# Perceiver block with a mixture of experts on one core: experts' rows binned by choice and expert, sums two deep, first product turned round

## The chip, the core and the metric

The kernel runs on one core of a Trainium2 chip. The metric is device time in microseconds (us) of one execution. A core has five instruction streams that meet through semaphores: PE (matrix products and transposes through the array), DVE, ACT and POOL (elementwise work, exponentials, small sums; POOL also issues the indirect DMAs), and SP, which issues plain DMAs. SBUF and PSUM are the on-chip memories; PE writes PSUM only.

## What is computed

Three residual layers on x (64 sequences of 64 tokens, 256 wide, float32), then a mixture of experts. Cut to what matters:

```python
x = x + xattn(layernorm(x), ctx, ctx, mask)     # stage A: 16 heads over 256 context tokens
x = x + linear_attn(layernorm(x))               # stage B: features elu+1, per sequence
h = layernorm(x)
y = h + attention(layernorm(h) * ln1)           # stage C: causal, 16 heads
xf = layernorm(y) * ln2
logits = xf @ router_w                          # 8 experts
rw, sel = top_k(softmax(logits), 2); rw = rw / rw.sum()
g = gelu(xf @ w1[expert])                       # 256 -> 512
out = x + y + sum over the two choices of (g @ w2[expert]) * rw
```

## The kernel before

**Main loop.** The 4096 tokens are 32 tiles of 128 (two sequences each). Turn n works on tile n in stage A, tile n-1 in stage B and tile n-2 in stage C with its router, all interleaved. Every engine has its own hand-written order of one turn (`turn(n)` in each engine's block); `late=-1` means that a step belongs to the next tile, `late=1` to the one before. The first turns and the last ones are written out (`in_turns`, `FIRST`, `LAST`), the rest is a hardware loop. The step tables (`PE_STEPS` and so on) turn a step's name into a semaphore's value, and `GROUPS` lists PE's result groups with their PSUM banks in PE's order, from which each group knows which reader must have emptied its bank. An engine works its order strictly from the front: a wait holds all that stands behind it.

**Router.** In stage C, `d_top` picks the two best experts of each row on DVE, `d_rank` counts on PE with products of one-hot rows how many earlier rows of the tile go to each expert, and `d_place` on DVE computes each row's place in `sorted_rows`, a table in HBM of 72 blocks of 128 rows (`BLOCKS`, 64 full blocks' worth of rows plus one spare per expert). Both choices of a token go to the same 8 bins. `d_tag` and `d_send` on POOL write expert, token and gate beside the row and send it by an indirect DMA. Before the loop ACT's queue clears the table (`rows_cleared`), then loads W1 and W2 (`experts_in`), in this order.

**Folding of norms.** POOL multiplies the norm weights into the matrices once: `fold_norms` at turn FIRST["B"] and `fold_expert_norms` (W1, two instructions, line 507) at turn FIRST["C"], each at the head of POOL's turn.

**Experts.** After the main loop, 18 turns of four blocks (slots v = 0 to 3). For a block PE transposes the 128 rows (line 1026, bank G), ACT copies them to xTe, PE multiplies with W1 (line 1034: two products of 512 columns, xTe is the stationary operand, W1 is streamed from an address that depends on the expert), ACT applies gelu into `he`, PE transposes that back (line 1042, four), DVE copies it out (line 1511), PE multiplies with W2 (line 1048: four products of 256 columns), DVE scales by the gate into ye (line 1517), and POOL adds the rows to `out` by an indirect DMA that accumulates (line 626). A float32 product shows as two records in the trace, so 'x4' of line 1034 is one block, 'x8' of line 1048 is one block. SP loads a slot's next rows (`xs`) once DVE has written ye.

POOL waits for each sum before it sends the next, since a token may stand in two blocks; behind the DMA's instruction stand:

```python
                    pool.wait_ge(result_sent[v], 16 * (i + 1))
                    pool.sem_inc(*epool_.tick(v, "sent"))
```

Below are the functions that the change touches, with the lines of the profile.

Of the kernel before, what the change touches and what calls it, by code (L numbers as in the profile page):

```python
# [26 lines left out]
BLOCKS = ROWS // P + E  # L27
# [19 lines left out]
FIRST = {"A": -1, "B": 0, "C": 1}  # L47
LAST = 3
# [3 lines left out]
        -1: ["xT", "q", "k0", "S0", "v0", "mT0"],  # L52
        0: ["k1", "v1", "S1", "ST0", "au0", "mT1", "ST1", "au1", "PV0", "PV1", "aT", "w"],
# [5 lines left out]
        -1: ["xT", "qk"],  # L59
        0: ["S", "mT", "v", "ST", "PV", "aT", "w", "xT4"],  # L60
        1: ["rt", "rk"],
# [6 lines left out]
        0: ["k0", "v0", "k1", "v1", "ex00", "ex01", "ex02", "ex03", "ex10", "ex11", "ex12"],  # L68
        1: ["ex13", "aT"],
    },  # L70
    "B": {
        0: ["xT", "qk", "ek0", "v", "ek1", "eq0", "eq1", "kv", "aT"],
# [9 lines left out]
        -1: ["bn", "ag", "ve", "xn", "qB", "mx0a", "mx0b"],  # L82
        0: ["me0", "mx1a", "mx1b", "me1", "rc", "nm"],
        1: ["x1"],
# [5 lines left out]
        -1: ["bn", "ag", "ve", "xn"],  # L90
        0: ["qB", "mx", "rc", "nm", "h", "x3", "bn4", "ag4", "ve4", "xn4"],
        1: ["top", "dl", "ix", "oh", "rk", "over", "new", "cum", "skip", "ahead", "hop", "hopped", "picked",
            "pages", "pos", "unused", "g1", "g2", "gate"],
# [5 lines left out]
        -1: ["rs", "mr", "mc"],  # L99
        0: ["xb"],  # L100
    },
    "B": {
        -1: ["rs"],
        0: ["tk0", "tk1", "tq0", "tq1", "xb"],
    },
    "C": {
        -1: ["rs"],
        0: ["xc", "sum", "rs4", "cp"],
        1: ["tag", "next"],
# [7 lines left out]
GROUPS = [("C.rt", (0,), 1), ("B.xT", (2,), 0), ("C.S", (4,), 0), ("B.qk", (2,), 0), ("C.rk", (3,), 1),  # L117
          ("A.v1", (0,), 0), ("C.mT", (1,), 0), ("A.S1", (4,), 0), ("B.kp", (0, 1), 0), ("B.v", (2,), 0),
          ("C.v", (3,), 0), ("C.ST", (4,), 0), ("B.qp", (2, 3), 0), ("B.kv", (0, 1), 0), ("A.ST0", (4,), 0),
          ("C.PV", (0,), 0), ("B.ao", (1, 2), 0), ("A.mT1", (3,), 0), ("A.ST1", (4,), 0), ("A.PV0", (3,), 0),  # L120
          ("B.aT", (1,), 0), ("B.w", (1,), 0), ("A.xT", (2,), -1), ("C.aT", (0,), 0), ("A.q", (2,), -1),
          ("A.k0", (0,), -1), ("C.w", (2,), 0), ("A.v0", (1,), -1), ("A.S0", (4,), -1), ("C.xT", (0,), -1),
          ("C.qk", (2,), -1), ("A.aT", (0,), 0), ("C.xT4", (3,), 0), ("A.w", (0,), 0), ("A.mT0", (1,), -1),
          ("A.k1", (3,), -1)]

EPE_STEPS = ["xT", "up", "hT", "down"]
EACT_STEPS = ["xT", "gelu"]
EDVE_STEPS = ["hT", "y"]
# [65 lines left out]
def build(nc, x, ctxT, mask, wq, bq, wk, bk, wv, bv, wo, bo, wqkv, proj, wout, bout, ln1, wattn, wproj, ln2,  # L194
          router, w1, w2, ident_d, hmask_d, causal_d, iota_d, before_d, earlier_d, row_d, token_d, sorted_d, out):
    with ExitStack() as ctx:
# [89 lines left out]
        cum8 = sb("cum8", [P, E, E])  # L286
        sc = sb("sc", [P, 128])
        pos = sb("pos", [P, TOP], U32)
        token = sb("token", [P, 1])
        used = sb("used", [P, E])  # L290
        first = sb("first", [P, E])
        unused = sb("unused", [P, 1])
# [5 lines left out]
        he = [pTf[:, v * FF:(v + 1) * FF] for v in range(ESLOTS)]  # L298
        hTe = [pTf[:, (ESLOTS + v) * FF:(ESLOTS + v + 1) * FF].rearrange("p (f t) -> p f t", f=FB) for v in range(ESLOTS)]
        ye = [sb(f"ye{v}", [P, D]) for v in range(ESLOTS)]  # L300
# [125 lines left out]
        def _(sp):  # L426
# [206 lines left out]
        def _(pe):  # L633
# [313 lines left out]
            def turn(n):  # L947
# [3 lines left out]
                if isinstance(n, int) and n == FIRST["C"]:  # L951
                    pe.wait_ge(folded, 2 * C)
# [617 lines left out]
```

## Time and profile before

| what | value |
|---|---|
| median of 3 runs | 1895.96 us (1894.38 to 1896.67) |
| the profiled execution: its own time | 1892.39 us |
| its span, first to last instruction | 1890.1 us |
| mean granted TensorE clock | 0.961 of full speed |
| PE busy | 1708.1 us (90%) |
| DVE, ACT, POOL busy | 846.9, 621.4, 629.6 us |
| chain that ended last | PE 64%, issue 16%, DMA 10%, DVE 4%, POOL 3% |
| DMA out<-ye,where in that chain | 9% |

The profile's page gives busy times, a strip of 40 slices, the chain of waits that ended last and groups of instructions by line. The trace behind it gives the same for any stretch: windows, waits and a timeline in order of time, where "[0.46 <-DVE xnB L1287]" says how long the engine stood idle before the row and who released it. "issue" is idle time that no wait in the trace explains. Matmuls overlap, so a row's length is more than its share: the distance to the next row's start is what it costs. "PEclk" 1.00 is the 2.4 GHz level and 0.5 the 1.2 GHz level.

### The profile page before, as it was taken

The numbers are of one execution on the slowest core, as the hardware profiler recorded it, in microseconds if no ns is written. First come the engines' busy times: TensorE is split into PE (matmuls) and PEld (weight loads), VectorE is DVE, ScalarE is ACT, GpSimd is POOL, SyncE is SP. The second block draws the span as 40 slices with busy tenths as digits, with TensorE's granted clock in tenths as the row PEclk, the third lists the DMA queues.
The fourth block names the chain that finished last, engine by engine and source line by source line (L and its number), as shares of the span: only waits on it lengthen the run. The fifth ranks groups of instructions, "written<-read, shape, count | busy, mean of one in ns | idle before, by whom it ended". The sixth has DMA issues, their size and how long they took to land.

```text
span 1890.1 us, 60353 instructions
## 1 busy us (share of the span) xinstructions
PE 1708.1 (90%) x22999; PEld 1286.8 (68%) x22999; DVE 846.9 (45%) x2567; ACT 621.4 (33%) x1205; POOL 629.6 (33%) x926
## 2 busy tenths in 40 slices
PE   4479999999999999999999999999998679988895
PEld 2357777777777777777777777777777446656553
DVE  2244555555545555555555545554554312222221
ACT  1123333333333333333333333333333123333331
POOL 2152333334333333333333333333333223323333
PEclk9679999999999999999999999999999589999997
DMA  8500000100000000001000000000000023333331
GB/s 291 201 16 20 26 24 29 32 24 24 26 26 24 24 28 24 24 24 38 24 24 24 29 24 24 24 28 24 24 23 11 18 43 59 53 56 53 53 51 19
DMA packets 65457, 75.97 MB, mean 40 GB/s; under 512 B 10220, under 2 KB 62316, under 8 KB 64876
## 3 DMA queue, kind: packets, MB, share of 16 engines
q1 hardware_dynamic: 44160, 38.16, 6.9%
q0 software_dynamic: 13440, 16.93, 5.2%
q10 hardware_dynamic: 7820, 20.35, 2.9%
q8 instruction: 28, 0.46, 0.1%
q14 instruction: 9, 0.07, 0.0%
HBM read 54.30 MB, written 31.74 MB: 46 GB/s over the span
## 4 chain that ended last, share of the span: by engine, by line
PE 64%; issue 16%; DMA 10%; DVE 4%; POOL 3%; ACT 2%; POOLq 0%; SPq 0%; DVEq 0%; ACTq 0%
DMA out<-ye,where 9%; PE R L759 8%; PE R L688 5%; PE G L732 4%; PE R L671 4%; PE G L742 4%; PE R L918 4%; PE R L779 3%; PE R L678 3%; PE R L1034 3%; PE R L665 3%; PE R L1048 3%; PE R L838 2%; PE R L700 2%; PE R L808 2%
## 5 line engine op out<-in xcount | busy, mean ns | idle before, releaser
L547 POOL TENSOR_SCALAR eb<-eb 128x512 f32<-128x512 f32 x128 | 188.7, 1487 | 346.9 <-ACT eb L1143 346.8
L759 PEld LDWEIGHTS R<-vS,pT 128*64 128x64 f32 x4096 | 142.1, 139 | 115.7 <-issue 112.1
L626 POOL DMA_INDIRECT out<-ye,where x72 | 112.1, 1557 | 255.4 <-issue 227.5
L759 PE MATMUL R<-vS,pT 128*64 128x51 f32 x4096 | 173.9, 229 | 22.4 <-issue 21.3
L1122 ACT ACTIVATE pT<-G,mask_col 128x512 f32<-128x512 f32 x256 | 158.4, 687 | 77.1 <-PE G L742 77.1
L1311 DVE TENSOR_REDUCE nmA<-G 128x4 f32<-128x1024 f32 x128 | 150.8, 1220 | 62.0 <-PE G L714 62.0
L1034 PE MATMUL R<-W,xTe 128*128 x288 | 141.0, 624 | 12.7 <-ACT xTe L1222 9.9
L1048 PE MATMUL R<-W,pT 128*128 x576 | 132.0, 382 | 9.8 <-DVE pT L1511 9.8
L678 PE MATMUL R<-ctxs,Wk 128*128 128x512 f32 x256 | 137.5, 622 | 0.0
L688 PE MATMUL R<-Wv,ctxs 128*128 128x256 f32 x512 | 136.4, 390 | 0.0
L1301 DVE TENSOR_SCALAR qB<-R,bqT,hmask 128x128 f32<-128x128 f32 x128 | 43.7, 404 | 204.0 <-PE R L700 204.0
L1048 PEld LDWEIGHTS R<-W,pT 128*128 128x128 f32 x576 | 108.0, 190 | 35.6 <-issue 22.6
L1511 DVE COPY pT<-G 128x512 f32<-128x512 f32 x72 | 47.9, 686 | 123.4 <-PE G L1042 123.4
L1143 ACT ACTIVATE eb<-R 128x512 f32<-128x512 f32 x128 | 76.4, 597 | 71.2 <-PE R L796 52.1
L1034 PEld LDWEIGHTS R<-W,xTe 128*128 128x128 f32 x288 | 52.2, 197 | 66.6 <-issue 66.6
L732 PE MATMUL G<-qB,kT 32*128 32x128 f32 x2048 | 77.5, 289 | 21.6 <-ACT pT L1170 14.6
L688 PEld LDWEIGHTS R<-Wv,ctxs 128*128 128x128 f32 x512 | 88.7, 193 | 11.0 <-issue 2.3
L918 PE MATMUL R<-v3S,pT 64*64 64x51 f32 x2048 | 88.9, 227 | 2.2 <-ACT pT L1170 1.3
L1105 ACT ACTIVATE kT<-R,bkT 128x512 f32<-128x512 f32 x64 | 44.0, 688 | 142.3 <-PE R L678 142.3
L918 PEld LDWEIGHTS R<-v3S,pT 64*64 64x64 f32 x2048 | 77.1, 143 | 12.5 <-issue 12.5
L732 PEld LDWEIGHTS G<-qB,kT 32*128 32x128 f32 x2048 | 66.1, 192 | 27.2 <-issue 25.5
L779 PE MATMUL R<-xTB,Wqkv 128*128 128x128 f32 x512 | 83.4, 289 | 0.5 <-ACT xTB L1095 0.5
(212 smaller groups left out, 3210.7 us busy)
## 6 DMA issues: line engine op xcount, KB each, us to landing
ctxs<-in_ctx SPq DMA_DIRECT2D x64, 256.0 KB, 2.9
sorted_rows<-in_empty_row ACTq DMA_DIRECT2D x1, 9360.0 KB
xs<-sorted_rows SPq DMA_DIRECT2D x72, 130.0 KB, 2.1
W<-in_L_ffn_w ACTq DMA_DIRECT2D x2, 4096.0 KB, 52.1
x_in<-in_x SPq DMA_DIRECT2D x32, 128.0 KB, 2.6
out<-result SPq DMA_DIRECT2D x32, 128.0 KB, 1.7
mask_u<-in_mask_BxS_bf SPq DMA_DIRECT2D x32, 64.0 KB, 2.9
out<-ye,where POOLq DMA_INDIRECT x72, 3.8
```

What stands on the lines that cost most here:

```text
L547: pool.tensor_scalar(eb[r][:, :], eb[r][:, :], 1.0, None, ALU.min).then_inc(*pool_["B"].tick(f"t{w}{r}"))
L626: pool.indirect_dma_start(out, bass.IndirectOffsetOnAxis(ap=where[v][:, 0:1], axis=0), ye[v][:, :], None, bounds_check=B * SQ - 1, oob_is_ ...
L678: m = pe.matmul(bank(f"A.k{c2}"), Wk[:, c, c2 * P:(c2 + 1) * P], ctxs[:, c, :, :].rearrange("p b k -> p (b k)"), start=c == 0, stop=c == C ...
L688: m = pe.matmul(bank(f"A.v{b}")[:, kh * D:(kh + 1) * D], ctxs[:, c, b, kh * P:(kh + 1) * P], Wv[:, c, :], start=c == 0, stop=c == C - 1)
L732: m = pe.matmul(G[:, j, k * P:(k + 1) * P], kT[r, c, b, kh * P:(kh + 1) * P], qB[r, c, b, :, :].rearrange("p h q -> p (h q)"), start=k == ...
L759: m = pe.matmul(o[SQ * b:SQ * b + SQ, head * HW:(head + WIDE) * HW], pT[:, c, 2 * b + kh, j, h2 * SQ:(h2 + 1) * SQ], vS[:, b, kh, head:hea ...
L779: m = pe.matmul(bank("B.qk")[:, k * P:(k + 1) * P], Wqkv[:, c, k * P:(k + 1) * P], xTB[:, c, :], start=c == 0, stop=c == C - 1)
L918: m = pe.matmul(o[t, head * HW:(head + WIDE) * HW], pT3[t, j, c, h2 * SQ:(h2 + 1) * SQ], v3S[t, head:head + WIDE, :].rearrange("p h w -> p ...
L1034: m = pe.matmul(ebank[v][1], xTe[v][:, c, :], W1[:, c, bass.ds(expert * FF, FF)], start=c == 0, stop=c == C - 1)
L1048: m = pe.matmul(ebank[v][1][:, 0:D], hTe[v][:, f, :], W2[:, bass.ds(expert * FB + f, 1), :].rearrange("p o n -> p (o n)"), start=f == 0, s ...
L1122: act.activation(pT[:, c, k, :, :], G[:, :, k * P:(k + 1) * P], ACT.Exp, bias=mask_col[:, kh, b:b + 1], scale=-1.0).then_inc(*act_["A"].ti ...
L1311: dve.tensor_reduce(nmA[:, c, g, 0:2], G[:, g, :].rearrange("p j (b k) -> p j b k", b=2), AX.X, ALU.min).then_inc(*dve_["A"].tick(f"mx{c}{ ...
```

## The change

It does four things. (1) Rows are binned by choice and expert: 16 bins, 80 blocks, the first choices in the first 40 blocks, the second ones in the last 40. (2) Within such a half no token comes twice, so POOL waits for the sum of two blocks earlier, and for all only at the end of a half. (3) The first product is turned round: DVE copies the expert's part of W1 (2 x 512 columns) to one of two fixed places (`w1e`, in the attention weights that are no longer needed), PE loads 128 x 128 pieces of it as the stationary operand and streams xTe, eight products of 128 columns. The result is already transposed, so gelu writes hTe directly, and the transposes of line 1042 and the copy of line 1511 go. The copy out to xTe moves from ACT to DVE, DVE reads the expert's number itself, and SP reloads a slot after DVE's copy of xTe and of the four words behind the row (`meta`). (4) The orders of the main loop are written anew on all engines: the turn is cut at another place (`FIRST["B"]` 1, `LAST` 4) and some steps change places.

Constants, and the fixed places for W1's parts:

```diff
-BLOCKS = ROWS // P + E
+BLOCKS = ROWS // P + TOP * E
+HALF = BLOCKS // TOP
...
-FIRST = {"A": -1, "B": 0, "C": 1}
-LAST = 3
+FIRST = {"A": -1, "B": 1, "C": 1}
+LAST = 4
...
-        he = [pTf[:, v * FF:(v + 1) * FF] for v in range(ESLOTS)]
+        w1e = [w[:, :, :].rearrange("p c n -> p (c n)")[:, 0:C * FF].rearrange("p (c n) -> p c n", c=C) for w in (Wqkv, Wattn)]
```

SP's turn and its reload of a slot:

```diff
+                A(a_load_mask)
                 A(a_load_ctx)
-                A(a_load_x)
+                A(a_load_x, late=-1)
                 C_(c_store, late=1)
-                A(a_load_mask, late=-1)
...
-                    sp.wait_ge(*edve_.done_before(v, "y", i))
+                    sp.wait_ge(*edve_.done_before(v, "xT", i))
```

POOL's turn (both folds stand ahead of it at turn 1) and its expert loop:

```diff
-                A(a_add_bias)
+                A(a_rstd)
+                C_(d_tag, late=2)
+                C_(d_send, late=2)
+                A(a_masks)
+                C_(c_keep, late=1)
+                C_(c_rstd)
+                C_(d_rstd, late=1)
+                B_(b_rstd)
+                C_(d_sum, late=1)
+                C_(d_copy, late=1)
                 B_(b_cap, "k", 0)
                 B_(b_cap, "k", 1)
+                A(a_add_bias)
                 B_(b_cap, "q", 0)
                 B_(b_cap, "q", 1)
-                C_(c_keep)
                 B_(b_add_bias)
-                A(a_rstd, late=-1)
-                C_(d_tag, late=1)
-                C_(d_send, late=1)
-                A(a_masks, late=-1)
-                C_(c_rstd, late=-1)
-                C_(d_sum)
-                C_(d_rstd)
-                C_(d_copy)
-                B_(b_rstd, late=-1)
...
+            def e_turn(i):
+                e_send(i, 0)
+                if not (isinstance(i, int) and i % (HALF // ESLOTS) == 0):
+                    e_sent(i - 1, 2)
+                e_send(i, 1)
+                if not (isinstance(i, int) and i % (HALF // ESLOTS) == 0):
+                    e_sent(i - 1, 3)
+                e_send(i, 2)
+                e_sent(i, 0)
+                e_send(i, 3)
+                e_sent(i, 1)
```

PE: `d_rank` is two products of 16 columns in place of five of 8; some steps in the middle of the turn change places; the products of the experts:

```diff
                 B_(b_attend, 2)
+                A(a_max_t, 1)
+                B_(b_attend, 3)
                 C_(c_attend, 3)
-                B_(b_attend, 3)
                 A(a_scores_t, 1)
-                A(a_attend, 0, 0)
                 B_(b_out_t)
                 A(a_less_max, 1)
                 B_(b_project)
+                A(a_attend, 0, 0)
+                A(a_x_t, late=-1)
                 A(a_attend, 0, 1)
-                A(a_x_t, late=-1)
...
+                pe.wait_ge(*edve_.done(v, "xT", i))
+                pe.wait_ge(*eact_.done_before(v, "gelu", i))
+                pe.sem_inc(pe_wait_taken, 1)
+                for f in range(FB):
                     for c in range(C):
...
+                        m = pe.matmul(ebank[v][1][:, f * P:(f + 1) * P], w1e[v % 2][:, c, f * P:(f + 1) * P],
+                                      xTe[v][:, c, :], start=c == 0, stop=c == C - 1)
...
+            def e_turn(i, last=False):
+                e_up(i, 0)
+                e_xT(i, 2)
+                e_up(i, 1)
+                e_down(i, 0)
+                e_xT(i, 3)
+                e_up(i, 2)
+                e_down(i, 1)
+                if not last:
+                    e_xT(i + 1, 0)
+                e_up(i, 3)
+                e_down(i, 2)
+                if not last:
+                    e_xT(i + 1, 1)
+                e_down(i, 3)
```

ACT copies nothing in the expert loop now and applies gelu straight into hTe. DVE's turn, second half, and its expert loop:

```diff
                 B_(b_features, "k", 1)
+                C_(d_gate, late=1)
+                B_(b_features, "q", 0)
+                B_(b_features, "q", 1)
+                C_(c_base)
+                B_(b_out)
+                A(a_max_t, 1)
                 A(a_stats, late=-1)
-                B_(b_features, "q", 0)
-                C_(d_gate, late=1)
-                B_(b_features, "q", 1)
+                C_(c_out)
                 A(a_norm, late=-1)
-                A(a_max_t, 1)
-                B_(b_out)
-                C_(c_out)
                 A(a_query, late=-1)
-                C_(c_base)
                 B_(b_residual)
...
+            def e_in(i, v, before):
+
+                dve.wait_ge(block_loaded[v], 16 * (i + 1))
+                dve.wait_ge(*before)
+                dve.sem_inc(wait_taken, 1)
+                expert = dve.value_load(xs[v][0:1, D:D + 1].bitcast(U32), min_val=0, max_val=E - 1)
+                dve.tensor_copy(w1e[v % 2], W1[:, :, bass.ds(expert * FF, FF)]).then_inc(*edve_.tick(v, "w1"))
+                dve.wait_ge(*epe_.done(v, "xT", i))
+                dve.tensor_copy(meta[v][:, :], xs[v][:, D:XW])
+                dve.tensor_copy(xTe[v][:, :, :].rearrange("p c t -> p (c t)"), ebank[v][0][:, 0:D]).then_inc(*edve_.tick(v, "xT"))
...
+            def e_turn(i, last=False):
+                e_in(i, 2, epe_.done(0, "up", i))
+                e_y(i, 0)
+                e_in(i, 3, epe_.done(1, "up", i))
+                e_y(i, 1)
+                if not last:
+                    e_in(i + 1, 0, epe_.done(2, "up", i))
+                e_y(i, 2)
+                if not last:
+                    e_in(i + 1, 1, epe_.done(3, "up", i))
+                e_y(i, 3)
```

`before` of `e_in(i, v)` is the first product of slot v-2, which reads the same place of `w1e`.

How the instructions stand, at two places. POOL at the start, written-out turns 0 and 1, before (mvA, mvB: the statistics of stages A and B that `a_rstd` and `b_rstd` finish; W: W1):

```order
L521 TENSOR_TENSOR xresA<-x_in,bo_b 128x256 [waits x_loaded,dve_steps_A2]
L511 TENSOR_TENSOR mvA<-mvA,mhalf 128x1 [waits dve_steps_A0]
L528 TENSOR_SCALAR mask_row<-mask_u 128x512 [waits mask_loaded,pe_steps_A1]
L532 COPY mask_col<-maskT 128x4 [waits act_steps_A2]
L511 TENSOR_TENSOR mvB<-mvB,mhalf 128x1 [waits dve_steps_B1]
L507 TENSOR_SCALAR W<-W,ln2T 128x4096 [waits experts_in]
L507 TENSOR_SCALAR W<-W,ln2T 128x4096
```

And with the change:

```order
L509 TENSOR_SCALAR W<-W,ln2T 128x4096 [waits experts_in]
L509 TENSOR_SCALAR W<-W,ln2T 128x4096
L513 TENSOR_TENSOR mvA<-mvA,mhalf 128x1 [waits rows_cleared,dve_steps_A0]
L530 TENSOR_SCALAR mask_row<-mask_u 128x512 [waits mask_loaded,pe_steps_A1]
L534 COPY mask_col<-maskT 128x4 [waits act_steps_A1]
L513 TENSOR_TENSOR mvB<-mvB,mhalf 128x1 [waits dve_steps_B1]
```

The mvA row of both pieces is tile 1's: it stood ahead of the two W1 instructions and now stands behind them.

DVE in the expert loop, with the change: slot 3's `e_in`, from its register load on, and slot 1's `e_y` behind it:

```order
L1530 TENSOR_LOAD xs3 [waits expert_pe_steps1]
L1530 ISA x2
L1531 ISA
L1531 COPY Wattn<-W1 128x1024
L1532 REGISTER_ALU
L1533 COPY meta3<-xs3 128x4 [waits expert_pe_steps3]
L1534 COPY xTe3<-G 128x256
L1537 REGISTER_ALU
L1538 REGISTER_ALU [waits expert_pe_steps1]
L1539 COPY where1<-meta1 128x1 [waits expert_pool_steps1]
L1540 TENSOR_SCALAR ye1<-G,meta1 128x256
```

Before, DVE held only the copy of line 1511 and the `where` and `ye` rows for a block; the register load, the copy of W1, `meta` and xTe are new on it, and each stands in front of an older block's `ye`.

## Rows read from the trace of the kernel before

**Rows 1.** Windows: length, busy us of PE, PEld, DVE, ACT, POOL, then clock, DMA.

```profile
1000.00:1043.44 43.44, 42.36 (x685) 32.83 (x682) 23.34 (x73) 15.87 (x32) 15.24 (x26) 1.00 0.08 26
1521.50:1871.90 350.40, 317.97 (x1296) 212.16 (x1296) 85.17 (x214) 110.76 (x179) 105.85 (x68) 0.98 0.31 51
```

**Rows 2.** Waits of PE in the steady stretch, 200 to 1400 us.

```profile
PE G L732 <- ACT pT L1170: 13.8, 28, 0.5
PE R L665 <- DVE xnB L1287: 12.4, 27, 0.5
```

**Rows 3.** Timeline of one turn of the expert loop, PE: start, us, instruction.

```profile
1654.49 0.60 PE L1026 MATMUL G<-ident,xs 128*128 128x128 f32 x4
...
1659.06 0.60 PE L1026 MATMUL G<-ident,xs 128*128 128x128 f32 x4
1659.49 0.60 PE L1042 MATMUL G<-ident,pT 128*128 128x128 f32 x4
...
1662.61 1.88 PE L1034 MATMUL R<-W,xTe 128*128 x4
1664.33 3.62 PE L1048 MATMUL R<-W,pT 128*128 x16
1667.79 1.04 PE L1042 MATMUL G<-ident,pT 128*128 128x128 f32 x8
...
1672.92 0.60 PE L1026 MATMUL G<-ident,xs 128*128 128x128 f32 x4
```

**Rows 4.** Timeline of the expert loop's first and last sums.

```profile
1537.38 0.47 DVE L1517 TENSOR_SCALAR ye<-R,xs 128x256 f32<-128x256 f32 x1
...
1538.74 1.61 POOL L626 DMA_INDIRECT out<-ye,where  x1 [21.34 <-DVE ye L1517]
...
1883.33 1.55 POOL L626 DMA_INDIRECT out<-ye,where  x1 [2.17 <-issue]
```

**Rows 5.** Timeline of a main turn, PE: products of 128 columns, between transposes.

```profile
751.47 0.61 PE L857 MATMUL R<-xTC,Wattn 128*128 128x128 f32 x4
751.91 0.38 PE L665 MATMUL R<-ident,atA 128*128 128x128 f32 x2
```

**Rows 6.** Prices for DVE: a copy inside SBUF, one out of PSUM, a register load.

```profile
18.06 0.28 DVE L1251 COPY bvR<-bvT 128x256 f32<-128x256 f32 x1
...
L1511 DVE COPY pT<-G 128x512 f32<-128x512 f32 x72 | 47.9, 686 | 123.4 <-PE G L1042 123.4
...
L1030 PEldq TENSOR_LOAD <-xs x72: 298/303/656, 1522.6 to 1858.3; - x72
```

**Rows 7.** The start: loads of the expert weights and what waits on POOL.

```profile
20.78 0.39 ACTq L1087 DMA_DIRECT2D W<-in_L_ffn_w  x1
21.20 0.49 ACTq L1088 DMA_DIRECT2D W<-in_L_ffn_w  x1
...
DMA to landing us min/median/max: 45.7/52.1/58.5
...
70.34 0.57 POOL L511 TENSOR_TENSOR mvA<-mvA,mhalf 128x1 f32<-128x1 f32 x1 [40.31 <-DVE mvA L1283]
...
91.51 21.24 POOL L507 TENSOR_SCALAR W<-W,ln2T 128x4096 f32<-128x4096 f32 x2
...
76.15 0.69 PE L665 MATMUL R<-ident,xnA 128*128 128x128 f32 x2
...
102.33 0.69 PE L665 MATMUL R<-ident,xnB 128*128 128x128 f32 x2 [11.28 <-DVE xnB L1287]
```

**Rows 8.** Timeline of a main turn: normalize of stage B, POOL beside it, ranks on PE.

```profile
756.58 0.80 DVE L1287 TENSOR_SCALAR xnB<-xa,mvB 128x256 f32<-128x256 f32 x1 [0.18 <-POOL mvB L511]
...
756.52 0.72 POOL L521 TENSOR_TENSOR xresA<-x_in,bo_b 128x256 f32<-128x256 f32 x1
...
759.91 0.17 PE L941 MATMUL R<-ohb,before 128*128 128x8 bf16 x1
...
760.04 0.69 PE L779 MATMUL R<-xTB,Wqkv 128*128 128x128 f32 x4
```

More of the change, by code:

```diff
@@ L632, in _ @@
+            for half in range(TOP):
+                start, end = half * (HALF // ESLOTS), (half + 1) * (HALF // ESLOTS)
+                e_turn(start)
+                with pool.Fori(start + 1, end) as i:
+                    e_turn(i)
+                e_sent(end - 1, 2)
+                e_sent(end - 1, 3)
         @block.tensor
@@ new lines, in e_down @@
+            def e_down(i, v):
+                expert = pe.value_load(meta[v][0:1, 0:1].bitcast(U32), min_val=0, max_val=E - 1)
+                pe.wait_ge(*eact_.done(v, "gelu", i))
+                for f in range(FB):
+                    m = pe.matmul(ebank[v][0][:, D:2 * D], hTe[v][:, f, :],
+                                  W2[:, bass.ds(expert * FB + f, 1), :].rearrange("p o n -> p (o n)"),
+                                  start=f == 0, stop=f == FB - 1)
+                m.then_inc(*epe_.tick(v, "down"))
@@ L1070, in _ @@
+            with pe.Fori(0, BLOCKS // ESLOTS - 1) as i:
+                e_turn(i)
+            e_turn(BLOCKS // ESLOTS - 1, last=True)
         @block.scalar
@@ L1437, in d_place @@
             def d_place(n):
-                s, r = sc, bank("C.rk")
-                end, over, new, skip, ahead, gap, shift = (s[:, k * E:(k + 1) * E] for k in range(7))
-                at_, hop, placed = s[:, 64:80], s[:, 80:96], s[:, 96:112]
-                both_ = lambda ap: ap.rearrange("p (k e) -> p k e", k=TOP)
-                each = lambda ap: ap.unsqueeze(1).to_broadcast([P, TOP, E])
+                s, r, w = sc, bank("C.rk"), TOP * E
+                end, over, skip, ahead, gap, shift, at_, hop, placed = (s[:, k * w:(k + 1) * w] for k in range(9))
+                by_choice = lambda ap: ap.rearrange("p (k e) -> p k e", k=TOP)
+                each = lambda ap: ap.unsqueeze(2).to_broadcast([P, TOP, E])
                 def link(name, ins):
@@ L1453, in d_place @@
+                link("rk", dve.tensor_tensor(end, r[:, w:2 * w], used[:, :], ALU.add))
+                dve.tensor_tensor(placed, at_, first[:, :], ALU.add)
                 link("over", dve.tensor_scalar(over, end, float(P), None, ALU.is_gt))
-                link("new", dve.scalar_tensor_tensor(out=new, in0=end, scalar=float(2 * P), in1=over, op0=ALU.is_gt, op1=ALU.add))
-                link("cum", dve.tensor_tensor(cum8[:, :, :], earlier[:, :, :], new.unsqueeze(1).to_broadcast([P, E, E]), ALU.mult))
@@ L1529, in build @@
+            e_in(0, 0, epe_.done_before(2, "up", 0))
+            e_in(0, 1, epe_.done_before(3, "up", 0))
+            with dve.Fori(0, BLOCKS // ESLOTS - 1) as i:
+                e_turn(i)
+            e_turn(BLOCKS // ESLOTS - 1, last=True)
     return nc
```

290 lines of the change are left out of this document (118 added, 172 removed).

## The prediction

> **What bounds the kernel now.** I read the windows first, then the waits of PE, then the timelines of one expert turn and of the start. A steady turn of the main loop takes 43.44 us, and PE is busy for 42.36 of them at full clock [rows 1]: this part is bound by PE's own work. In 27 or 28 turns seen, PE waits twice in each, 0.49 us for ACT's exponentials of stage C and 0.46 us for the normalized rows of stage B [rows 2]. The expert stage runs from 1521.5 us to the span's end, 368.6 us: PE has work until 1871.9 (350.4 us for 18 turns, 19.5 us each, 318.0 busy) [rows 1]. PE's own undisturbed turn is 18.43 us [rows 3]. POOL's sums start at 1538.74 first and at 1883.33 last, 71 steps of 4.85 us, so four blocks need 19.4 us [rows 4]: the sums set the pace, since each waits for the one before, and PE, whose slots come free late, follows. They also leave a backlog: the last sum starts 11.4 us after PE's last product.
>
> **Experts, PE.** Per block before: two transposes 0.215 us (four take 0.43), first product 1.72, four transposes back 0.43, second product 3.46/2 = 1.73, together 4.10 us [rows 3]. After: the four transposes go, and the first product is eight of 128 columns. Two such products, between transposes, take 0.44 us from start to start [rows 5], so eight take 1.76. A block is 0.215 + 1.76 + 1.73 = 3.70 us, a turn 14.8 us. There are 80 blocks instead of 72: 296 us, against 295 us of work before. The turning saves what the eight extra blocks cost; the gain must come from waits.
>
> **Experts, POOL.** A sum's instruction takes 1.55 us, and the least pace seen, alone, is 2.17 us of idle time more [rows 4]. With the wait two sums back, 1.55 us of the younger one lies inside the wait; even if a sum took all of today's 4.85 us, two in flight give 2.4 us a block, less than PE's 3.70. POOL goes off the path.
>
> **Experts, DVE.** This engine takes over new work with an order of its own. Let PE's turn start at 0 with the first product of slot 0: slot 1's starts at 1.98, the second products end at 5.5 (slot 0), 9.2 (1), 12.9 (2), 14.8 (3), the first product of slot 3 starts at 9.4. DVE does `e_in` of slot 1 for the next turn only after `ye` of slot 2, which ends at 12.9 + 0.7 = 13.6 (0.2 to be released, 0.47 and a small copy), and PE wants it at 14.8 + 2.0 = 16.8: 3.2 us. The same 3.2 us hold for slot 3 (behind slot 0's next `ye`). Slots 0 and 2 have 4 us. What `e_in` costs: the register load, 0.30 us on PE's queue and 0.2 for its arithmetic [rows 6]. The copy of W1's part, 1024 elements, is not in the trace. Its bounds are four times the SBUF copy of 256 elements, 1.1 us (less if part of the 0.28 is fixed), and twice the PSUM copy of 512, 1.4 us [rows 6]; I take 1.1, the same memory and operation. Then `meta` 0.15, xTe 0.4, releases 0.2. Together 2.4 us, 0.8 inside the 3.2: no wait. Gelu lies under 2 us of other products and is all that ACT has left.
>
> **Experts, ends.** The first product starts some 2.3 us after the first rows (the 2.4 above), and PE comes out of an idle time at the 1.2 GHz level: the clock of 0.98 over 350 us [rows 1] is 7 us lost in the whole stage, of which I give 3 to the start. After the last product: 0.7 for `ye`, 0.89 from `ye`'s end to the sum's start, and 6.8 from there to the span's end [rows 4], 8.4. The stage: 2.3 + 3 + 296 - 0.4 (two slots' transposes lie before) + 8.4 = 309.3, against 368.6: **-59 us**.
>
> **The start.** This is the part that speaks against the change. `fold_expert_norms` takes 21.24 us on POOL [rows 7]. It stood behind tile 1's `a_rstd` (70.34 us) and ran from 91.5; now it stands ahead of it and waits for both weights. These landed at 20.78 + 45.7 = 66.5 and 21.20 + 58.5 = 79.7, 4096 KB in 13.2 us. The clearing ahead of them in the queue grows by 8 blocks of 130 KB, 3.4 us at that rate. So the fold runs from 83.1 to 104.3, tile 1's norm follows, and PE's transpose of it, the next instruction that PE can do, comes 1.5 us later, at 105.9 instead of 76.15: +29.8. Before, PE lost 11.28 us further on, because stage B's normalize stood still during the fold [rows 7]; of these 1.4 stay, as PE reached that point before its input could be there without a fold. That is -9.9, and +19.9 in all. Against it PE pays one period at the low clock less, about 1 us. I take **+19 us**. Two things limit it: if the weights landed earlier it would shrink, down to nothing at 63 us; the larger clearing could cost 5 more.
>
> **Main loop.** The cut at another place moves no work. What moves past something: `a_stats`, `a_norm` and POOL's `a_rstd` of the next tile come later; adding up durations in the new order, I find them done about 1 us before PE's transpose, and `me1` and stage B's output about 0.3 us before their readers (estimates, and thin ones). `a_add_bias` leaves the place beside stage B's normalize, where that takes 0.80 us beside POOL's 0.72 [rows 8] and ends 0.14 us after it, so it stood until POOL was done. But `d_sum`, the same kind of operation on the same size, takes that place; so PE's 0.46 us stays. The chain to the 0.49 us wait is unchanged. Ranking needs two products for five, which start over 0.13 us in all [rows 8]: -0.08 us a turn, **-2 us**. SP's loads of x, mask and context still come well before their readers.
>
> **Sum.** 1892.4 - 59 + 19 - 2 = 1850.4 us against the profiled execution; the median lies 3.6 us above it, so **1854 us**. 0.2% of the median (3.8 us) is about what a measurement of this kernel can tell from no change.
>
> **Rivals.**
> 1. *DVE comes late* in the experts. Rows 8 show a DVE operation on SBUF standing until POOL's is over. The sum's instruction starts 0.89 us after `ye`, just as DVE copies W1's part, and lasts 1.55. If it holds DVE, the copy starts at 2.45 and `e_in` ends at 4.3 instead of 2.4: 1.1 us late, twice a turn, 42 us. If DVE is first, only `meta` waits and 0.3 us are lost, 10 us. Middle: +24, 1878 us. For it: both touch SBUF at that moment in each block. Against: POOL only writes addresses for a DMA, and no row here shows a sum and a large SBUF copy together. The Trainium skill, page "SBUF — State Buffer", section "SBUF: two separate sides", calls the port pair of VectorE and GpSimd an exclusive lock held for a whole instruction, by whichever starts first, and says that an fp32 copy inside SBUF takes it and that GpSimd's descriptors then wait. By its rule this rival holds in one of its two forms.
> 2. *The main loop gets slower.* `d_copy` now follows `d_sum` at once; if stage B's normalize stands for it too, that is 0.4 us a turn, 12 us in 31 turns, and the margins of 0.3 us may break: 1870 us.
> 3. *The start costs nothing*, because the weights are there earlier or PE's order lets it go on: 1835 us.
> 4. *Sums do not overlap* (slower): if two accumulating DMAs in flight are worked off one after the other, POOL keeps 4.85 us a block, for 80 blocks: 17.2 + 79 x 4.85 + 6.8 = 407 us, +39 instead of -59: 1952 us. It turns slower than before from 4.15 us a block. Against it: much of the 4.85 is a wait that nothing fills.
> 5. *Narrow products are bound by their weight loads* (slower): the loads of the expert stage take 212.16/1296 = 0.164 us each [rows 1]; 16 in a row would be 2.6 us instead of 1.76, 69 us in all: 1923 us. Against: in rows 5 each record of 128 columns has its own load and costs 0.11 us. The Trainium skill, page "TensorE: Matmul & The Clock Gate", section "Back-to-back issue gap", gives about 81 ns for a matmul of 128 columns with its load and 131 ns for 512, 2.5 times more per column; the first product would be 4.3 us and the stage some 200 us longer, an estimate by that page. Rows 5 do not agree: 0.44 us for a quarter of the columns of 1.72.
>
> **Chances.** Forecast 0.57; rival 1 0.15; rival 2 0.10; rival 3 0.08; rival 4 0.06; rival 5 0.04. Faster by over 0.2%: 0.90. Within: 0.01. Slower: 0.09. The forecast's own range is 1843 to 1866 (the start between +14 and +24, up to 8 us of small waits in the experts). The range takes in rivals 1 to 3: 1834 to 1886.
>
> **What would show it.** Right: expert turns of 14.8 us, PE without gaps there, sums' starts 3.7 us apart; W1's fold from about 83 us with PE idle until 106; a steady turn of 43.4 us. Wrong: gaps ahead of the first products of slots 1 and 3 released by DVE (rival 1), sums still 4 us or more apart (4), eight products over 2 us (5), a steady turn over 43.8 us (2).

## The result and the profile after

| | before | after |
|---|---|---|
| median of the runs, us | 1895.17 (4 runs, 1887.71 to 1896.67) | 1863.99 (4 runs, 1861.00 to 1865.03) |
| profiled execution, span, us | 1890.1 | 1862.6 |
| first expert rows at PE, us | 1521.51 | 1541.57 |
| expert stage, to the span's end, us | 368.6 | 321.0 |

The ratio of the runs is 0.9841, 95% interval 0.9812 to 0.9869: faster by 1.6%. The forecast was 1854.0 us, 10 us too low; the range held the time. In the spans of the profiled executions the experts gave 47.6 us (-59 forecast) and everything ahead of them cost 20.1 (+17 forecast).

The page of after: busy time of the engines, granted clock in 40 slices, two of the costliest groups.

```profile
PE 1705.3 (92%) x23687; PEld 1362.7 (73%) x23687; DVE 877.4 (47%) x2719; ACT 578.4 (31%) x1125; POOL 659.9 (35%) x935
...
PEclk9588899999999999999999999999999968999999
...
L629 POOL DMA_INDIRECT out<-ye,where x80 | 137.3, 1716 | 182.1 <-DVE ye L1540 149.6
...
L1068 PE MATMUL G<-W,pT 128*128 x640 | 153.1, 382 | 4.1 <-ACT pT L1249 4.1
```

**The start** [answers rows 7]. Timeline of POOL, then of PE, in after.

```profile
79.99 21.21 POOL L509 TENSOR_SCALAR W<-W,ln2T 128x4096 f32<-128x4096 f32 x2 [49.57 <-DMA W<-in_L_ffn_w]
101.18 0.57 POOL L513 TENSOR_TENSOR mvA<-mvA,mhalf 128x1 f32<-128x1 f32 x1
...
102.66 0.69 PE L691 MATMUL R<-ident,xnA 128*128 128x128 f32 x2 [48.85 <-DVE xnA L1301]
```

It runs as the prediction had it: the fold waits for the weights, tile 1's norm waits for the fold, PE waits 48.85 us for the norm. The transpose comes 26.5 us later than before (76.15), not 29.8. Stage B's wait of 11.28 us is gone, and the next tile's `xnB` on DVE comes at 163.1 us instead of 147.7: +15.4.

**The clock.** Windows of after: length, busy us of PE, PEld, DVE, ACT, POOL, granted clock, DMA share, GB/s.

```profile
104.00:143.40 39.40, 34.07 (x458) 25.35 (x455) 13.86 (x28) 11.63 (x22) 9.18 (x10) 0.89 0.07 20
143.40:152.00 8.60, 8.60 (x96) 6.34 (x95) 2.02 (x6) 2.12 (x4) 0.19 (x1) 0.66 0.01 2
152.00:183.50 31.50, 29.71 (x461) 23.03 (x461) 13.00 (x25) 11.75 (x23) 8.60 (x8) 1.00 0.09 24
183.50:200.40 16.90, 16.90 (x190) 13.06 (x188) 4.00 (x13) 3.58 (x7) 1.72 (x4) 0.50 0.01 2
```

From 183.5 to 200.4 us PE is busy throughout, but at the lower level (0.50, which is 1.2 GHz): the work of some 8.4 us at 2.4 GHz takes 16.9. Just before, PE had gaps (busy for 2.88 of the 4 us from 180). Before, the trace has no such stretch there. This explains why the distance to before grows from 15.4 us at 163 to 23.7 at the next tile's `xnB` (214.4 against 190.7).

**One turn of the experts** [answers rows 3]. Timeline of after: ACT, POOL and DVE at the turn's first products, then PE.

```profile
1655.79 1.28 ACT L1249 ACT_TABLE_LOAD   x1 [4.85 <-PE R L1060]
1656.10 1.56 POOL L629 DMA_INDIRECT out<-ye,where  x1 [0.30 <-issue]
1656.48 0.69 DVE L1531 COPY Wqkv<-W 128x1024 f32 x1 [1.95 <-PE R L1060]
1657.08 1.32 ACT L1249 ACTIVATE pT<-R 128x512 f32<-128x512 f32 x2
...
1657.83 1.99 PE L1068 MATMUL G<-W,pT 128*128 x8 [0.21 <-ACT pT L1249]
1659.65 0.38 PE L1050 MATMUL G<-ident,xs 128*128 128x128 f32 x2
1659.87 1.95 PE L1060 MATMUL R<-xTe,Wqkv 128*128 128x128 f32 x16
1661.66 1.89 PE L1068 MATMUL G<-W,pT 128*128 x8
1663.39 0.38 PE L1050 MATMUL G<-ident,xs 128*128 128x128 f32 x2
```

From start to start: transposes 0.22 us, first product 1.79 (1659.87 to 1661.66), second 1.73. A block is 3.74 us (1659.65 to 1663.39), and three of four follow each other without a gap. One does not: ACT waits for slot 0's first product, *then* loads a table for 1.28 us, then applies gelu to slot 0 and slot 1; PE has finished slot 1's first product by then and stands until slot 0's second product can start. The same pattern comes back after 15.41 us. The table load stands in the loop, once a turn:

The groups of ACT in after (line, engine, operation, count; busy, mean ns; idle before):

```profile
L1249 ACT ACT_TABLE_LOAD x20 | 25.7, 1283 | 110.8 <-PE R L1060 110.8
```

PE's waits in after, 1560 to 1850 us (total, times, longest): this is its only one.

```profile
PE G L1068 <- ACT pT L1249: 4.1, 19, 0.2
```

The row shows only 0.2 us a turn, because the row of the first product ahead of it lasts 1.95 us, 0.16 longer than the 1.79 after which a next product starts; PEld, which carries the weight loads, stands for 0.40 us at this place. The turn's length shows the whole of it: experiment 2. Steady waits of the main loop in after [answers rows 2], 200 to 1400 us:

```profile
PE G L758 <- ACT pT L1195: 13.2, 27, 0.5
PE R L691 <- DVE xnB L1301: 7.9, 28, 0.3
```

### The profile page after: what moved, and what is told of

Read it like the earlier page. It is cut to its first block and busy times, and to the rows that moved or that the text cites. A ratio compares the mean times of both kernels' runs of the same rounds, so it can differ in the third digit from the quotient of the medians.

```text
span 1862.6 us, 62381 instructions
## 1 busy us (share of the span) xinstructions
PE 1705.3 (92%) x23687; PEld 1362.7 (73%) x23687; DVE 877.4 (47%) x2719; ACT 578.4 (31%) x1125; POOL 659.9 (35%) x935
## 5 line engine op out<-in xcount | busy, mean ns | idle before, releaser
L629 POOL DMA_INDIRECT out<-ye,where x80 | 137.3, 1716 | 182.1 <-DVE ye L1540 149.6
L1068 PE MATMUL G<-W,pT 128*128 x640 | 153.1, 382 | 4.1 <-ACT pT L1249 4.1
L704 PE MATMUL R<-ctxs,Wk 128*128 128x512 f32 x256 | 142.8, 643 | 0.6 <-DVE xa L1346 0.6
L1068 PEld LDWEIGHTS G<-W,pT 128*128 128x128 f32 x640 | 115.4, 190 | 20.1 <-issue 7.6
L1315 DVE TENSOR_SCALAR qB<-R,bqT,hmask 128x128 f32<-128x128 f32 x128 | 43.8, 405 | 155.9 <-PE R L726 155.9
L513 POOL TENSOR_TENSOR mvB<-mvB,mhalf 128x1 f32<-128x1 f32 x32 | 20.1, 627 | 218.1 <-DVE mvB L1297 218.1
L714 PEld LDWEIGHTS R<-Wv,ctxs 128*128 128x128 f32 x512 | 87.4, 190 | 10.2 <-issue 1.8
L1249 ACT ACTIVATE pT<-R 128x512 f32<-128x512 f32 x80 | 47.8, 597 | 137.6 <-PE R L1060 135.0
L1359 DVE SCALAR_TENSOR_TENSOR qpS<-R,eb 128x512 f32<-128x512 f32 x64 | 44.3, 692 | 93.5 <-POOL eb L549 93.5
L758 PEld LDWEIGHTS G<-qB,kT 32*128 32x128 f32 x2048 | 67.0, 193 | 26.7 <-issue 24.7
```

The source lines that it names most:

```text
L629: pool.indirect_dma_start(out, bass.IndirectOffsetOnAxis(ap=where[v][:, 0:1], axis=0), ye[v][:, :], None, bounds_check=B * SQ - 1, oob_is_ ...
L704: m = pe.matmul(bank(f"A.k{c2}"), Wk[:, c, c2 * P:(c2 + 1) * P], ctxs[:, c, :, :].rearrange("p b k -> p (b k)"), start=c == 0, stop=c == C ...
L714: m = pe.matmul(bank(f"A.v{b}")[:, kh * D:(kh + 1) * D], ctxs[:, c, b, kh * P:(kh + 1) * P], Wv[:, c, :], start=c == 0, stop=c == C - 1)
L758: m = pe.matmul(G[:, j, k * P:(k + 1) * P], kT[r, c, b, kh * P:(kh + 1) * P], qB[r, c, b, :, :].rearrange("p h q -> p (h q)"), start=k == ...
L1068: m = pe.matmul(ebank[v][0][:, D:2 * D], hTe[v][:, f, :], W2[:, bass.ds(expert * FB + f, 1), :].rearrange("p o n -> p (o n)"), start=f == ...
```

## The experiments

All ratios are to the kernel before on the same chip. The granted clock differs from execution to execution, and the time with it: 11 executions of the kernel before took from 1885.84 us (clock 0.965) to 1897.20 (0.959). So beside the medians I compare points of the traces that lie before or after such stretches. Experiments 1 to 4 ran on one chip, 5 to 8 on a second, 9 and 10 on a third; the medians of the kernel before there were 1892.43, 1890.79 and 1890.59 us, so a difference of medians between these groups holds up to 2 us of the chip.

**1. The changed kernel again.** No edit.

> The changed kernel once more, beside its variants on one chip, so that they are compared with it and not only with the kernel before: 1864 us (1861 to 1866). Of its trace: if the low clock at 184 to 204 us (0.50, after which everything is 8.3 us later) is brought on by how the start runs, it is there again at the same place; if it is chance, it is elsewhere or missing, and the time moves by up to 8 us from execution to execution.

1862.65 us (1857.81 to 1864.04, 5 runs), 0.9845 [0.9823, 0.9867]. The profiled execution, 1856.0 us of span, was its fastest. Window of its trace at this place:

```profile
163.10:206.50 43.40, 41.78 (x669) 32.33 (x669) 19.91 (x46) 14.78 (x31) 11.96 (x15) 1.00 0.07 19
```

No low clock here: from the second tile's `xnB` to the third's it takes 43.8 us, in after 51.3. Of the profiled executions with the changed kernel's start, three more have a turn of such a length there (experiments 6 to 8: 51.0 to 51.2 us) and experiment 2 does not (43.8). So the same kernel runs with it and without it, and it is 8 us large. That the change has no part in it is not shown: experiment 5, which keeps the new order, has it too (51.0), while before and experiment 4, with the old order, take 43.1 us at this place. What decides it stays open.

**2. Table loaded once.** ACT's first turn is written ahead of the loop.

```diff
-            with act.Fori(0, BLOCKS // ESLOTS) as i:
+            e_gelus(0)
+            with act.Fori(1, BLOCKS // ESLOTS) as i:
+                e_gelus(i)
```

> ScalarE's first turn of the experts is written ahead of the loop, so that the table is loaded once and not 20 times. Theory: the load of 1.28 us ahead of the turn's first GELU keeps the second product of slot 0 waiting, 0.38 us of gap and 0.1 us at its start; without it a turn takes 14.9 instead of 15.41 us, 19 turns give back 9 us: 1855 us. Rival: that gap is the wait for slot 0's meta data or for the matrix unit's own queue, and stays without the load: 1863 to 1864 us, turns still 15.4.

1852.42 us, 0.9788 [0.9767, 0.9809]: 10.2 us under experiment 1, whose runs it does not touch. One table load of GELU is left instead of 20. A turn, by its window, now has PE busy from end to end:

```profile
1651.09:1666.03 14.94, 14.94 (x107) 13.97 (x106) 6.49 (x20) 2.39 (x4) 7.07 (x6) 1.00 0.39 67
```

The stage takes 312.0 us (1539.86 to 1851.9) instead of 321.1 in experiment 1, which is 9.1 of the 10.2. The theory holds, the rival falls.

**3. Fold in pieces.** Eight pieces, two, three and three of them in turns 1 to 3, behind `d_copy`.

```diff
-                if isinstance(n, int) and n == FIRST["C"]:
-                    fold_expert_norms()
...
                 C_(d_copy, late=1)
+                if isinstance(n, int) and FIRST["C"] <= n < LAST:
+                    fold_expert_norms(((0, 1), (2, 3, 4), (5, 6, 7))[n - FIRST["C"]])
```

> The fold of the experts' weights is cut into 8 pieces of 1024 columns (2.7 us each), two, three and three of them in the gaps of three turns, behind what the turn's tiles wait for. Theory: A.rstd no longer stands behind 21.2 us of fold, the transpose of xnA of tile 1 comes at 76 instead of 102.7 us, every later step 15.4 us earlier or more (before, the fold held xnB up by another 11.3 us, which goes too), so 1864 - 15 to -26: 1838 to 1849 us; the lower end if the low clock at 184 to 204 us goes with the idle stretch at the start. Rival: the weights' arrival (the transposes' other inputs) holds the start up to about 100 us anyway: 1860 to 1864 us.

1829.22 us (1821.69 to 1830.42), 0.9658 [0.9634, 0.9682]: 33.4 us under experiment 1, 7 more than the theory's largest (28.4 between the two profiled executions; experiment 1's was its fastest). PE's timeline, then DVE's, then DVE's of experiment 1:

```profile
52.88 0.69 PE L695 MATMUL R<-ident,xnA 128*128 128x128 f32 x2
...
68.53 2.07 PE L708 MATMUL R<-ctxs,Wk 128*128 128x512 f32 x2 [11.36 <-DMA ctxs<-in_ctx]
...
83.70 0.44 PE L695 MATMUL R<-ident,xnB 128*128 128x128 f32 x2 [0.94 <-DVE xnB L1305]
...
128.10 1.22 DVE L1305 TENSOR_SCALAR xnB<-xa,mvB 128x256 f32<-128x256 f32 x1 [0.18 <-POOL mvB L516]
...
161.78 0.41 DVE L1301 TENSOR_SCALAR xnB<-xa,mvB 128x256 f32<-128x256 f32 x1 [0.17 <-POOL mvB L513]
```

Tile 1's transpose now starts at 52.88 us, and not at 76: DVE normalizes `xnA` of tile 1 at 47.79 us, where before it came to it at 70.95 only, and PE of before stood until 72.06, three groups of products ahead of that transpose. The next bound is the contexts of tile 1. From the second tile on, `xnB` comes 32 to 34 us earlier than in experiment 1 (second tile: 128.1 against 161.8). What I had missed is that the new order starts faster than the old once the fold is out of its way; experiment 5 measures it.

**4. New experts, old main loop.** The experts' stage, bins and ranking of the changed kernel with the orders, step tables and fold place of the kernel before.

```diff
-FIRST = {"A": -1, "B": 1, "C": 1}
-LAST = 4
+FIRST = {"A": -1, "B": 0, "C": 1}
+LAST = 3
...
```

> The new experts' stage, ranking and bins with the main loop's orders, step tables and the fold's place of the kernel before. Theory: the expert rows start at 1521.5 us as before and the stage takes 321.0 as in the changed kernel, so a span of 1842.5 and a median of 1844 us, and the start and the first turns of the new order cost 20 us net. Rival: the new order of the main loop is worth something that the trace of the whole hides (the deeper pipeline empties 3 us faster at the end, the steady waits are shorter): then 1848 us or more.

1844.41 us, 0.9751 [0.9729, 0.9773]; first expert rows at 1518.63, stage 321.1 us. So the experts, with the new bins and ranking, are worth some 48 us by themselves, and the rest of the change costs 18 in the medians.

**5. Fold behind B.rstd.** Only the fold's place is the old one.

```diff
-                if isinstance(n, int) and n == FIRST["C"]:
-                    fold_expert_norms()
-                    pool.wait_ge(rows_cleared, 16)
-                    pool.sem_inc(pool_wait_taken, 1)
                 A(a_rstd)
...
                 B_(b_rstd)
+                if isinstance(n, int) and n == FIRST["C"]:
+                    fold_expert_norms()
+                    pool.wait_ge(rows_cleared, 16)
+                    pool.sem_inc(pool_wait_taken, 1)
```

> Only the fold is put back to where it stood, behind B.rstd of turn 1, uncut; order and experts are the changed kernel's. Theory: xnA's transpose comes at about 76 us, the first xnB of tile 0 waits some 11 us for the fold's first half, as before, and the time is that of the variant with the old main loop: 1846 us (1843 to 1849). Rival: the new order of the main loop has a price of its own at the start, which the old fold's place does not give back: 1852 us or more.

1835.97 us (1835.07 to 1843.10), 0.9714 [0.9692, 0.9736]: 26.7 us under experiment 1 and 8.4 under experiment 4 (by the ratios, which leave the chips' difference out, 24.8 and 7.0). Both my numbers fall, the theory's on the low side. Rows of PE, then of DVE:

```profile
68.85 2.07 PE L704 MATMUL R<-ctxs,Wk 128*128 128x512 f32 x2 [10.36 <-DMA ctxs<-in_ctx]
...
93.75 0.69 PE L691 MATMUL R<-ident,xnB 128*128 128x128 f32 x2 [10.45 <-DVE xnB L1301]
...
82.98 10.72 DVE L1301 TENSOR_SCALAR xnB<-xa,mvB 128x256 f32<-128x256 f32 x1 [0.67 <-POOL mvB L513]
...
139.14 0.41 DVE L1301 TENSOR_SCALAR xnB<-xa,mvB 128x256 f32<-128x256 f32 x1 [0.18 <-POOL mvB L513]
```

The fold's place alone is worth 22.6 us at the second tile's `xnB` (139.1 against experiment 1's 161.8), or 24.0 against after's 163.1. With the fold at the same place, the new order has that `xnB` at 139.1 and the old one at 147.7: 8.6 us in favour of the new order. So the start's +15.4 us is about 23 to 24 for the fold less 8.6 for the order. The profiled execution (span 1841.3) had the low clock at its third tile, which hides this in its span; at the same clock of 0.964 experiments 4 and 5 took 1841.51 and 1843.10 us, so of the 8.4 us between the medians some is the clock's. The five executions here fall into two groups, 1835.1 to 1836.0 and 1841.9 to 1843.1 us; the profiled one, with the stretch, is of the upper.

**6. Products as before.** 16 bins and sums in flight, but the first product 512 columns wide and its result transposed back; with it ACT's copy to xTe, both table loads a turn and SP's later reload of a slot come back too.

```diff
-EPE_STEPS = ["xT", "up", "down"]
-EACT_STEPS = ["gelu"]
-EDVE_STEPS = ["w1", "xT", "y"]
+EPE_STEPS = ["xT", "up", "hT", "down"]
+EACT_STEPS = ["xT", "gelu"]
+EDVE_STEPS = ["hT", "y"]
...
```

> 16 bins and sums in flight together as in the changed kernel, but the experts' products as before: 512 columns wide with the rows as weights, GELU, four transposes, a copy. Theory: the sums no longer set the pace (4.9 us apart before) and the matrix unit's own turn of 18.4 us does: 20 turns, 369 us, and 12 for the ends, 381 against 321: 1862.7 + 60 = 1922 us. Rival: sums in flight were most of the gain and the turned product little: turns under 17 us, 1895 us or less.

1921.20 us, 1.0161 [1.0133, 1.0189], as expected, and slower than before. PE's timeline:

```profile
1651.27 3.72 PE L1073 MATMUL R<-W,pT 128*128 x16 [0.54 <-DVE pT L1536]
...
1669.70 3.71 PE L1073 MATMUL R<-W,pT 128*128 x16 [0.55 <-DVE pT L1536]
```

The turn is 18.43 us, exactly PE's own of [rows 3], now that the sums do not set the pace. The gain per block (4.86 to 4.61) does not pay for eight more blocks: the stage takes 381.3 us (1540.66 to 1922.0) against 368.6 before. The rest of the 30 us over before lies ahead of the experts.

**7. One sum at a time.** Bins and turned product stay.

```diff
-                e_send(i, 0)
...
-                e_sent(i, 1)
+                for v in range(ESLOTS):
+                    e_send(i, v)
+                    e_sent(i, v)
```

> Each sum is waited for before the next is issued, as before; bins and turned product stay. Theory: the sums set the pace at the 4.85 us of the kernel before: 80 x 4.85 = 388 us, and 15 for the ends, 403 against 321: 1862.7 + 82 = 1945 us. Rival: a sum waited for costs only what its landing takes beyond a block's 3.85 us, about 0.5 us a block: 1903 us.

1950.94 us, 1.0312 [1.0287, 1.0336]. POOL's timeline:

```profile
1651.48 1.55 POOL L629 DMA_INDIRECT out<-ye,where  x1 [3.51 <-issue]
1656.95 1.56 POOL L629 DMA_INDIRECT out<-ye,where  x1 [3.92 <-issue]
1661.97 1.55 POOL L629 DMA_INDIRECT out<-ye,where  x1 [3.47 <-issue]
```

Starts lie 5.0 to 5.5 us apart here (4.92 over all 80), and PE waits for DVE, which waits for them. It is 6 us over the theory's 1945, as a sum took more than the 4.85 assumed. The prediction's rival 4 describes this course, with 1952 as its number. Experiments 6 and 7 together: on 80 blocks neither sums in flight nor the turned product is enough alone. With serial sums a faster PE cannot be used; with PE's old products, sums in flight save less than the bins' extra blocks cost. The turned product with the old 72 blocks and serial sums was not run; at the sums' pace of 4.85 us a block it would have had nothing to gain, by estimate.

**8. W1 copied twice.**

```diff
+                dve.tensor_copy(spare[v % 2], W1[:, :, bass.ds(expert * FF, FF)])
                 dve.tensor_copy(w1e[v % 2], W1[:, :, bass.ds(expert * FF, FF)]).then_inc(*edve_.tick(v, "w1"))
```

> VectorE copies each block's W1 part twice, the second time to a place that nothing reads (0.69 us more a block, 2.8 a turn). Theory: a slot's input is ready 1.6 to 2.0 us before the matrix unit asks for it, so one more copy stays hidden: 1861 to 1865 us, and only the scatter issues on GpSimd beside it get longer. Rival (the prediction's first): VectorE is nearly the bound in the experts; two copies push it over in one or two slots of a turn: 1868 us or more, with gaps of 0.3 to 0.7 us ahead of the first products of slots 1 and 3.

1865.06 us (1853.15 to 1868.17, 6 runs), 0.9845 [0.9817, 0.9872], the same as experiment 1. Turns are still 15.41 us, PE has the same one wait of 4.1 us. DVE's slack is more than a copy of 0.69 us. The second half of the theory fell: the scatters did not get longer (1699 ns mean, 1716 in after).

**9. Both mends.** Experiments 2 and 3 in one kernel.

> The fold in eight pieces and the table loaded once, together. Theory: they lie in different stages and add up: 1829.2 - 9.1 (the turn of 14.9 us in place of 15.4, 19 times) = 1820 us, 1814 to 1823 by the granted clock. Rival: an earlier or busier course of the experts costs clock, and part of one is lost: 1825 us or more.

1816.41 us (1811.26 to 1824.48, 6 runs), 0.9607 [0.9585, 0.9629]. They add up: by the ratios, loading the table once gives 9.6 us on top of experiment 3.

**10. Bulk loads later.** As 9, and ACT issues W1 and a quarter of the clearing in turn 1, the rest of the clearing in turn 2, W2 in turn 3. Since W1 lands later, POOL's eight pieces of the fold move too, to turns 2 and 3, four in each, so turn 1 has none.

```diff
-            act.dma_start(W1[:, :, :], w1.rearrange("(c p) n -> p c n", p=P)).then_inc(experts_in, 16)
-            act.dma_start(W2[:, :, :], w2.rearrange("(f p) n -> p f n", p=P)).then_inc(experts_in, 16)
...
+                if n == 1:
+                    for c in range(C):
+                        act.dma_start(W1[:, c, :], w1[c * P:(c + 1) * P, :]).then_inc(w1_in, 16)
+                    clear(0, BLOCKS // 4)
+                if n == 2:
+                    clear(BLOCKS // 4, BLOCKS)
+                if n == 3:
+                    act.dma_start(W2[:, :, :], w2.rearrange("(f p) n -> p f n", p=P)).then_inc(experts_in, 16)
```

> As the kernel with both, and the 18.4 MB that the experts alone need (the cleared rows, W1, W2) are no longer loaded while the first tiles are waited for, but in turns 1, 2 and 3 of the main loop. Theory: with both alone the matrix unit waits 11.4 us for tile 1's contexts, which were issued at 38 us and landed at 68, and GpSimd for the mask before that; without the bulk beside them they land in some 4 us, as later in the loop, and the start gives back 15 to 20 us: 1802 us (1798 to 1808). Rival: the transfers then hold up the contexts of tiles 2 to 4 in the same way and the time is only moved: 1815 us or more.

1809.14 us (1804.73 to 1812.58), 0.9569 [0.9552, 0.9587], the best of the study, 53.5 us (2.9%) under experiment 1. It lies between the theory's range (up to 1808) and the rival (1815 or more), close to the theory. PE no longer waits for contexts; its first wait after 51 us is the first row here. The second is `xnB` of the second tile, which experiment 9 has at 130.26; the last is a wait of PE between 200 and 1400 us (total, times, longest):

```profile
66.73 1.13 PE L704 MATMUL R<-Wo,aTA 128*128 128x256 f32 x4 [0.47 <-ACT aTA L1136]
...
113.19 1.21 DVE L1323 TENSOR_SCALAR xnB<-xa,mvB 128x256 f32<-128x256 f32 x1 [0.17 <-POOL mvB L517]
...
PE R L871 <- DVE qpS L1381: 6.0, 25, 0.4
```

The first `xnB` comes at 70.2 us instead of 83.1 in experiment 9 (-12.9), the second 17.1 us earlier, inside the 15 to 20 expected. How much of this belongs to the loads and how much to the fold's pieces, which left turn 1 with them, is not separated. The profiled executions differ by 12.5 us, the medians by 7.3. Some 2.5 us are a steady turn of 43.63 instead of 43.54 us: PE now waits 0.24 us a turn for `qpS` on DVE, a wait that experiment 9 does not have. Why `qpS` comes later is open. The rest I put down to the clock, which is not shown.

## Why the prediction was right, and where it was off

**Experts, waits: right.** Sums in flight took POOL off the path, the sums followed PE's pace, PE ran without gaps but for one. Experiment 7 confirms what it would have been otherwise, and experiment 6 that the bins without the turned product lose. The turning saves what the eight extra blocks cost, as forecast: 80 blocks of 3.74 us are 299 us, against 295 us of work before.

**Experts, size: the step that failed is "Gelu lies under 2 us of other products and is all that ACT has left".** ACT also has a table load in each turn of the loop. Table loads stood in before's trace too (36 of 1283 ns, two a turn), ahead of operations with room around them, and I read them as gone with the copies; one a turn stayed. Forecast turn 14.8, measured 15.41; without the load 14.94 (experiment 2). The load is 9 of the stage's 11.7 us over the forecast (309.3 against 321.0). Of the rest, eight narrow products at 1.785 us for 1.76 make 2 us in 80 blocks, and the tail (last product to the span's end) 8.9 for 8.4 another 0.5.

**DVE: right, for partly wrong prices.** The copy of 1024 elements took 0.69 us, where I took 1.1. It was never late (experiment 8).

**The start: right in mechanism, +15.4 for +19.** The fold began at 79.99 instead of 83.1: the larger clearing put the weights' landing off by hardly anything (79.8 against 79.7, issued 0.8 us earlier). That is 3.1 of the 3.6 us. Beyond it, stage B's wait of 11.28 us went whole where 1.4 was to stay, and the microsecond of low clock that the sum gave back is not seen. In experiment 1 the start costs 14.1. What the sum did not separate are two effects of opposite sign, 23 to 24 us for the fold ahead of tile 1's norm and -8.6 for the new order (experiments 3, 5). The prediction called the fold the part that speaks against the change, and it is.

**Main loop: wrong by 5 us, and covered up.** The medians of the 27 or 28 periods of `xnB` from 200 to 1400 us are 43.44 us before, 43.37 with the old order and new ranking (experiment 4), 43.54 after. So the ranking gives 0.07 us a turn, as forecast (0.08), but the new order costs 0.17, 5 us over 29 turns, where "the cut at another place moves no work" had nothing. PE's wait for `xnB` even shrank, 12.4 to 7.9 us in all; its busy time grew instead, 42.29 us a turn in experiment 4, 42.62 after. The traces show where, start to start, in one turn near 1000 us, experiment 4 first: products of `Wattn` with the stage C input (two groups) 1.78 to 1.84 and 0.86 to 0.97, of `Wq` 1.00 to 1.09, of `kvs` with `qpS` 1.14 to 1.21; back come 0.11 at `Wqkv` with `xTB` and 0.06 at the values of stage C. These are the same products with other neighbours. Which neighbour costs what stays open.

**The whole.** Ahead of the experts: 15.4 start, 8.3 low clock, 2.8 for 27 turns that are 0.10 us longer, less some 6 that came back in the loop and the drain, makes the 20.1 measured. The traces have these 6: before has two longer periods (44.58 and 46.15 us) between 1000 and 1400 us where after has one (44.84), 2.5 us; and from the last `xnB` to the first expert rows it takes 70.6 us at a mean clock of 0.64 before and 67.3 at 0.72 after, 3.3 us. The profiled execution of after lies at the median of its runs, and not 3.6 us below it, as I had carried over from before: runs scatter by their clock, and one offset says nothing. That the range (1843 to 1866) held 1864 is in part luck: ahead of the experts, the start's 3.6 us under the forecast and the 6 us that came back stand against 8.3 us of low clock and 5 of the new order, none of the last three in the sum.

**Rivals.** 1 (DVE late): no gap by DVE in any turn, falls. POOL's sums, 74 of 80 beside a copy of W1, take 1.55 to 2.00 us (mean 1.72; 1.56 in experiment 6, which has no such copy), while the copy stays at 0.69 (median of 80, maximum 0.82). What happens depends on where in the sum the copy starts. In experiment 7, 45 of the 80 sums have the copy start 0.09 to 0.44 us after them, and neither grows (1.55 or 1.56, and 0.69). In after, where the copy starts 1.05 to 1.23 us into the sum, the sum ends 0.08 to 0.10 us after the copy, as here (POOL, then DVE):

```profile
1670.83 1.99 POOL L629 DMA_INDIRECT out<-ye,where  x1 [0.30 <-issue]
...
1672.04 0.69 DVE L1531 COPY Wqkv<-W 128x1024 f32 x1 [2.09 <-issue]
```

Where it starts 0.33 us or more ahead of the sum, the sum ends 1.42 to 1.49 us after it (1.59 to 1.80 long); and in six cases, 1.23 to 1.28 us in, the sum keeps its 1.55 and the copy takes 0.76 to 0.82. So the two do hold each other up, but in these rows only when they meet at the sum's start or towards its end, by at most 0.45 us for POOL, which has slack, and 0.13 for DVE. A wait of an instruction's whole length shows for the fold alone: 10.72 us for a normalize that takes 0.81, beside one half of 10.6 us. Beside a piece of the cut fold (2.8 us, started 0.05 us earlier) the normalize took 1.21 or 1.22 us (experiment 3). The Trainium skill, page "SBUF — State Buffer", section "SBUF: two separate sides", has an exclusive lock for both cases, held for the whole instruction. For the uncut fold the trace agrees, for its pieces and for the sums it does not as far as "whole" goes.

2 (main loop over 43.8): not reached, but its direction was right. 3 (start free): falls. 4: falls; experiment 7. 5: falls, 1.79 us for eight products. The Trainium skill, page "TensorE: Matmul & The Clock Gate", section "Back-to-back issue gap", makes narrow products 2.5 times dearer per column; here 128 columns at a time take 1.79 us and 512 took 1.72, and the trace does not agree with it.

## What to carry to other kernels

When a loop's bound moves to another engine, look in the trace for what runs in the loop's body without standing in the kernel's text: here a table load behind a wait was on the path in every turn, and with the first turn written out one load was left of 20. A one-time job on a shared engine belongs in pieces into the gaps of early turns, behind what the next tile waits for; against the pieces, placed whole it cost 33.7 us ahead of tile 1's norm and 11.0 behind stage B's (second tile's `xnB`: 161.8, 139.1, 128.1). And pair changes that relieve two limits: on the 80 blocks here either one alone made the kernel slower.

## What the hardware showed beyond this

- The same program has its clock fall to the 1.2 GHz level at one place in some executions and not in others: 16.9 us at 0.50 in after, none in its repetition, a difference of 8 us of 1860.
- In experiment 3, two loads of contexts (512 KB together), issued at 38 us on SP's queue, let PE start at 68.5 (the later landed after 30.1 us), with 18,592 KB of bulk transfers issued ahead of them on ACT's queue, while 3.5 us is the median landing over the run; with the bulk issued later PE did not wait for them.
- A scatter-add waited for singly took mostly 4.7 to 5.5 us from start to start, as before; with the wait two sums back, 2.0 us apart was reached (in after's turn, between slots 2 and 3).
